# Key count by the comparison's sum, one-column operations on GpSimd, earlier token mask, reordered setup

## The diff under test

- Key count: the comparison of L1189 gets an `accum_out`, so that it sums what it writes into `cnt`; the reduce of L1192 and its semaphore go. The factor -1/BIG moves out of the comparison and of `steps`; -BIG comes in again through a new table `spare_big`, and the second comparison turns from `is_le` to `is_ge`.
- Norms: the epsilon addition (L1297, one column) moves from VectorE to GpSimd, into the item `rstd` ahead of the power. `mv` becomes a ring of two, with a wait of `bn_aggr` for the epsilon of the norm two before; GpSimd waits for the end of the norm two before.
- Flags: both tests (L1091, L1099) move from VectorE to GpSimd, as items 0.02 slot behind VectorE's absolute maximum.
- Token mask: from 1.47 slots (1.50 in stage 1's own table) ahead of its slot's start to 2.34.
- Setup: VectorE's memsets come first, then the tables from the constants, then the scales (new semaphore `scales_done`), then the masks and the key bias. ScalarE's Q and GpSimd wait for `scales_done`; SP's wait moves to its first mask load. The mask tables on TensorE and ScalarE come after their third item instead of their first.
- Due times: most entries of the tables change, mostly by less than 0.05 slot.

```diff
-OWN = {0: dict(max=0.09, rXT=-0.07, V=0.44, q0=-0.67, residual=3.23, ..., keys=-1.37, K=-1.19, XT=-1.45, ...
+OWN = {0: dict(max=0.11, rXT=0.06, V=0.46, q0=-0.92, residual=2.76, ..., keys=-1.65, K=-1.09, XT=-1.47, ...
...
-       1: dict(rL=0.11, ..., XT=-1.34, q0=-0.68, K=-0.79, keys=-0.67, PV=2.88, SM=-1.3, ...
+       1: dict(rL=0.13, ..., XT=-1.13, q0=-0.87, K=-0.77, keys=-0.69, PV=2.8, SM=-1.32, ..., TM=-2.34),
...
         if a == 0:
             put("DVE", n + o["seen0"], "seen0", b)
+            put("POOL", n + o["seen0"] + 0.02, "seen0", b)
...
-            put("POOL", n + o["SM"] - 0.20, "token mask", n)
+            put("POOL", n + o["TM"], "token mask", n)
...
-            once(ready_dve, 1)
-
             for kind, b in ORDER["SP"]:
...
                 elif kind == "mask":
+                    once(scales_done, 1)
...
             for step, it in enumerate(ORDER["PE"]):
-                if step == 1:
+                if step == 3:
                     make_tables()
...
                     _, n, h = it
                     a = att(n)
-                    once(ready_dve, 1)
+                    once(scales_done, 1)
...
+            dve.memset(half[:, :], -0.5)
+            dve.memset(ones_b[:, :], 1.0)
+            for i in range(3):
+                dve.memset(V16[i][:, :, DK:DK + 1], 1.0)
+                dve.memset(V16[i][:, :, DK + 1:32], 0.0)
+            dve.memset(mask_i[:, :], 0)
+            for i in range(2):
+                dve.memset(nmax[i][:, :], 0.0)
+                dve.memset(q0[i][:, :, :], 0.0)
             dve.wait_ge(consts_in, 16)
...
-            dve.tensor_scalar(steps[:, :], iota, -1.0 / BIG, None, ALU.mult)
+            dve.tensor_copy(steps[:, :], iota)
...
+            dve.tensor_scalar(spare_big[:, :], spare[:, :], -BIG, None, ALU.mult)
...
-            dve.tensor_scalar(CB[:, at:at + 8], CB[:, at:at + 8], DK2 ** -0.5, None, ALU.mult)
+            dve.tensor_scalar(CB[:, at:at + 8], CB[:, at:at + 8], DK2 ** -0.5, None, ALU.mult).then_inc(scales_done, 1)
+            dve.wait_ge(all_masks_in, 16)
+            dve.tensor_scalar(Pr[2][0:BATCH, P:2 * P], Pr[2][0:BATCH, 0:P].bitcast(I32), 0.0, -BIG, ALU.is_equal,
+                              ALU.mult).then_inc(bias_done, 1)
+            dve.wait_ge(masks_in, 16)
+            dve.tensor_scalar(whole(0), Pr[1][:, 0:P].bitcast(I32), 0.0, -BIG, ALU.is_equal,
+                              ALU.mult).then_inc(mask_whole, 1)
             dve.wait_ge(masks_turned, 1)
             dve.tensor_copy(key_bias[:, :], M[TILES - 1][:, 0:BATCH]).then_inc(ready_dve, 1)
...
-                    dve.tensor_scalar(ne[:, :], tile_of(it)[:, 0:P], spare_row[:, 0:1], -1.0 / BIG, ALU.not_equal,
-                                      ALU.mult).then_inc(tile_dve, 1)
+                    dve.tensor_scalar(ne[:, :], tile_of(it)[:, 0:P], spare_row[:, 0:1], 0.0, ALU.not_equal,
+                                      ALU.add, accum_out=cnt[:, :]).then_inc(tile_dve, 1)
                     dve.wait_ge(tile_dve, done("tile_dve", it))
-                    dve.tensor_reduce(cnt[:, :], ne[:, :], AX_X, ALU.add).then_inc(len_cnt, 1)
-                    dve.wait_ge(len_cnt, done("length", n))
                     dve.reciprocal(lval[:, :], cnt[:, :]).then_inc(len_val, 1)
                     dve.wait_ge(len_val, done("length", n))
-                    dve.tensor_scalar(ne[:, :], steps[:, :], cnt[:, 0:1], lval[:, 0:1], ALU.is_le,
+                    dve.tensor_scalar(ne[:, :], steps[:, :], cnt[:, 0:1], lval[:, 0:1], ALU.is_ge,
                                       ALU.mult).then_inc(len_row_done, 1)
...
-                            scalar=spare[:, half_of:half_of + 1], in1=chunks(k[:, half_of, :]), op0=ALU.mult,
+                            scalar=spare_big[:, half_of:half_of + 1], in1=chunks(k[:, half_of, :]), op0=ALU.mult,
...
-                    dve.bn_aggr(mv[:, :], stats[:, :]).then_inc(var_done, 1)
+                    i, m = AT["norm"][key], on_ring(mv, "norm", key)
+                    if i >= 2:
+                        once(eps_done, i - 1)
+                    dve.bn_aggr(m[:, :], stats[:, :]).then_inc(var_done, 1)
...
-                    dve.tensor_scalar(on_ring(rstd, "norm", key)[:, :], mv[:, 1:2], EPS, None,
-                                      ALU.add).then_inc(eps_done, 1)
...
             once(ready_act, 1)
-            once(ready_dve, 1)
+            once(scales_done, 1)
...
+                elif kind == "seen0":
+                    b = it[1]
+                    pool.wait_ge(abs0, done("batch", b))
+                    pool.tensor_scalar(seen0[lane(b)][:, :], absmax[lane(b)][:, :], 0.0, None,
+                                       ALU.is_gt).then_inc(seen0_done, 1)
...
                 elif kind == "rstd":
                     key = it[1:]
+                    pool.wait_ge(var_done, done("norm", key))
+                    i, r = AT["norm"][key], on_ring(rstd, "norm", key)
+                    if i >= 2:
+                        before = INDEX["norm"][i - 2]
+                        if scaled_by_act(before):
+                            pool.wait_ge(normed_act, done("norm_act", before))
+                        else:
+                            pool.wait_ge(normed, done("norm_end", before))
+                    pool.tensor_scalar(r[:, :], on_ring(mv, "norm", key)[:, 1:2], EPS, None,
+                                       ALU.add).then_inc(eps_done, 1)
                     pool.wait_ge(eps_done, done("norm", key))
```

More of the change, by code:

```diff
@@ L112, in wide @@
     return att(n) == WIDE
[L115 to L119, removed]
@@ L135 @@
-BROAD = dict(XT=-0.643, Q=-0.434, Q1=0.228, K=-0.368, K1=0.398, S=-0.06, S1=0.518, V=0.062, V1=0.856, TP=0.742,
-             TP1=1.098, PV=0.962, PV1=1.258, E3=1.51, sums=0.43, sums1=0.82, scale=0.148, scale1=0.244,
-             rXT=-0.054, rK=0.024, rQ=0.006, rV=0.066, rTP=0.012, rPV=0.102, max=-0.055, exp=0.172, rE3=-0.012,
-             LNe=0.442, LN3=0.09, rK1=-0.06, rQ1=-0.018, rV1=-0.012, rTP1=0.09, rPV1=-0.03, max1=-0.007,
-             exp1=0.208)
+NARROW = dict(XT=-1.2, TM=-2.02, SM=-1.29, K=-0.92, Q=-0.86, L=-0.38, V=0.3, CT=0.3, MT=0.86, PV=2.62, E1=3.2,
+              E2=3.6, E3=3.7, XF=4.48, F1=4.66, F2=4.88, seen0=-1.21, seen1=3.87, keys=-0.98, q0=-0.74,
+              mask_row=-0.18, residual=3.02, LN=3.4, T=1.5, H=0.5, rXT=-0.03, rCT=-0.04, rK=-0.03, rQ=0.01,
+              rL=0.11, rV=0.11, rMT=-0.01, rPV=0.03, rE1=0.05, rE2=0.05, rE3=0.03, rF1=0.01, rF2=0.05, max=0.12,
+              exp=0.12, LNe=0.27, LN3=0.08, LNf=0.05, rXF=0.07)
@@ L142 @@
+BROAD = dict(XT=-0.757, Q=-0.434, Q1=0.216, K=-0.404, K1=0.398, S=-0.048, S1=0.542, V=0.074, V1=0.7, TP=0.754,
+             TP1=1.11, PV=1.004, PV1=1.234, E3=1.51, sums=0.418, sums1=0.622, scale=0.202, scale1=0.49, rXT=0.066,
+             rK=-0.078, rQ=0.024, rV=-0.024, rTP=0.006, rPV=0.126, max=0.017, exp=0.25, rE3=0.006, LNe=0.472,
+             LN3=0.006, rK1=-0.018, rQ1=0.042, rV1=-0.102, rTP1=0.102, rPV1=0.03, max1=-0.085, exp1=0.202)
 SETUP = {"ln1b": ("BT", "ln1b"), "f0": ("BC", "f0"), "lnfb": ("BT", "lnfb"), "q2": ("BC", "q2"), "k2": ("BC", "k2"),
@@ L230, in make_orders @@
             put("DVE", n + o["seen1"], "seen1", b)
+            put("POOL", n + o["seen1"] + 0.02, "seen1", b)
         if a in XT_FOR_FF:
@@ L383, in build @@
         ones_b, steps = sb("ones_b", [P, P], BF16), sb("steps", [P, P], BF16)
-        half = sb("half", [P, 1])
+        half, spare_big = sb("half", [P, 1]), sb("spare_big", [P, 2])
         spare, own, q_rows = sb("spare", [P, 2]), sb("own", [P, 2]), sb("q_rows", [P, 4, 2])
```

69 lines of the change are left out of this document (26 added, 43 removed).

## What the kernel has to compute

```python
# block 0: self-attention (causal), then cross-attention, each masked by a length and by zero tokens
lengths = jnp.sum(energy[:, :, 0, :] != 0, axis=-1)          # from the first query's row
energy = jnp.where(cols[None, None, None, :] >= lengths[:, :, None, None], -jnp.inf, energy)
score = jax.nn.softmax(energy / jnp.sqrt(dk), axis=-1)
mask0 = 1.0 - jnp.all(x == 0, axis=2, keepdims=True)         # a flag per token
z = _mha(x, x, Wq1, Wk1, Wv1, mask0, causal=True)
x1 = _layernorm(x + z, ln1_g, ln1_b)
mask1 = 1.0 - jnp.all(x1 == 0, axis=2, keepdims=True)
z = _mha(x1, context, Wq2, Wk2, Wv2, mask1, causal=False)    # K and V of the context times mask1
x2 = _layernorm(x1 + z, ln2_g, ln2_b)                        # then a 256-wide feed-forward, third norm
# every norm: (x - mean) / sqrt(var + 1e-5) * g + b
```

## Baseline

| | us |
|---|---|
| median of 3 timed runs | 2408.44 |
| lowest, highest | 2404.12, 2409.41 |
| the profiled execution | 2405.55 |
| its span in the trace | 2403.8 |
| TensorE busy | 2345.7 (98%) |
| VectorE busy | 1541.7 (64%) |
| ScalarE busy | 1368.9 (57%) |
| GpSimd busy | 856.5 (36%) |

### Profiler output for the unedited kernel

How to read it: one execution, slowest core, us unless ns; L and a number is a source line. 1 busy time by engine, 2 the same in 40 slices (tenths; PEclk the granted TensorE clock), 3 DMA queues, 4 the chain that set the end, 5 groups by cost and what they waited for, 6 DMA issues and landing times.

```text
span 2403.8 us, 73575 instructions
## 1 busy us (share of the span) xinstructions
PE 2345.7 (98%) x30353; PEld 1975.7 (82%) x30353; DVE 1541.7 (64%) x3410; ACT 1368.9 (57%) x3238; POOL 856.5 (36%) x1444
## 2 busy tenths in 40 slices
PE   8999999999989999999998999999999899999998
PEld 6788888888778888888877888888887788888887
DVE  6886654446888664444688866444478886644446
ACT  4556655546556666554655666654465566655455
POOL 2464322223346432222334743222333463312232
PEclk9999999999999999999999999999999999999999
DMA  5300000000100000000010000000001000000000
GB/s 157 133 3 2 3 2 1 1 1 11 44 5 2 3 2 2 1 1 1 17 40 2 2 3 2 1 1 1 1 24 33 2 2 3 2 2 1 1 1 19
DMA packets 23789, 32.48 MB, mean 14 GB/s; under 512 B 2304, under 2 KB 22176, under 8 KB 23328
## 3 DMA queue, kind: packets, MB, share of 16 engines
q1 hardware_dynamic: 23456, 27.78, 3.6%
HBM read 23.57 MB, written 4.19 MB: 12 GB/s over the span
## 4 chain that ended last, share of the span: by engine, by line
PE 90%; POOL 3%; DVE 3%; issue 3%; ACT 1%; DMA 0%; SPq 0%; POOLq 0%; DVEq 0%; ACTq 0%
PE M L580 51%; PE SC L776 14%; PE M L586 10%; PE M L810 6%; PE SC L792 3%; PE M L827 3%; PE SC L624 2%; POOL Kx L1344 1%; DVE nmax L1223 1%; POOL seen_diag L1361 1%; POOL Y L1370 1%; POOL rstd L1376 0%; ACT Pr L973 0%; POOL q L1331 0%; ACT Qx L952 0%
## 5 line engine op out<-in xcount | busy, mean ns | idle before, releaser
L580 PE MATMUL M<-XT,W 128*128 128x128 f32 x4096 | 523.3, 277 | 0.0
L580 PEld LDWEIGHTS M<-XT,W 128*128 128x128 f32 x4096 | 490.6, 192 | 13.7 <-issue 3.3
L1223 DVE TENSOR_REDUCE nmax<-SC 128x8 f32<-128x1024 f32 x320 | 390.5, 1220 | 121.0 <-PE SC L776 120.2
L1344 POOL TENSOR_SCALAR Kx<-K,own,k_ones 128x128 f32<-128x128 f32 x640 | 289.0, 466 | 313.5 <-PE SC L776 225.6
L776 PE MATMUL SC<-Kx,Qx 32*128 32x128 f32 x5120 | 365.6, 280 | 14.9 <-DVE Kx L1202 8.8
L776 PEld LDWEIGHTS SC<-Kx,Qx 32*128 32x128 f32 x5120 | 317.4, 186 | 71.4 <-issue 59.9
L982 ACT ACTIVATE Pr<-SC 128x1024 f32<-128x1024 f32 x256 | 263.2, 1028 | 191.2 <-PE SC L776 191.2
L776 PE MATMUL SC<-Qx,Kx 32*128 32x128 f32 x5120 | 371.6, 283 | 0.1
L1376 POOL TENSOR_TENSOR rstd<-rstd,half 128x1 f32<-128x1 f32 x256 | 171.7, 671 | 502.4 <-DVE rstd L1297 500.5
L776 PEld LDWEIGHTS SC<-Qx,Kx 32*128 32x128 f32 x5120 | 310.4, 186 | 2.9 <-issue 2.4
L952 ACT ACTIVATE Qx<-M,q_bias,q_scale 128x128 f32<-128x128 f32 x640 | 241.1, 460 | 122.5 <-PE M L580 120.9
(11 more groups left out here) (144 smaller groups left out, 4091.4 us busy)
## 6 DMA issues: line engine op xcount, KB each, us to landing
X<-x SPq DMA_DIRECT2D x32, 128.0 KB, 2.2
c_in<-ctx_in SPq DMA_DIRECT2D x32, 128.0 KB, 2.2
out<-X SPq DMA_DIRECT2D x32, 128.0 KB, 1.7
RV<-row_vec SPq DMA_DIRECT2D x1, 2304.0 KB, 8.7
W<-w_k SPq DMA_DIRECT2D x5, 256.0 KB, 4.0
W<-w_q SPq DMA_DIRECT2D x5, 256.0 KB, 4.1
W<-w_v SPq DMA_DIRECT2D x5, 256.0 KB, 3.9
W<-w_f SPq DMA_DIRECT2D x1, 1024.0 KB, 6.4
```

The costliest lines, as they stand in the source:

```text
L580: last = pe.matmul(dst, a, b, start=(k == 0), stop=(k == len(lhsTs) - 1))
L1223: dve.tensor_reduce(nm, SC[h][:, :].rearrange("p (g c t) -> p g c t", c=KC, t=P), AX_X, ALU.max, negate=True).then_inc(maxima, 1)
L1344: last = pool.tensor_scalar(kx[:, half_of, c * P:(c + 1) * P], k[:, c * P:(c + 1) * P], own[:, half_of:half_of + 1], k_ones[:, half_of, c: ...
```

## On the chip

Run time went down by 1.0%.

The changed kernel takes 2382.00 us (median of 20 runs, 2381.09 to 2383.2, and one disturbed run of 2418.66 with a granted clock of 0.948), the kernel before 2407.12 beside it (2402.36 to 2410.33). The ratio is 0.9896, 95% interval 0.9889 to 0.9902: 25.1 us or 1.04% less. The forecast was 2383.0, in 2367 to 2398: 22.4 us less than the profiled execution of the kernel before. The profiled spans are 2379.7 and 2403.8 us, so the two traces differ by 24.1.

What follows compares the result with a forecast made beforehand. TensorE was taken as the bound, busy 2345.7 of 2403.8 us, leaving 58.1 to win. Terms -3.0 - 2.3 - 0.4 - 8.3 - 9.5 + 1.0 + 0.15 = -22.4 from 2405.6 gave 2383; range 2367 to 2398.

Steps and rivals of the forecast that it cites:

- Setup, -3.0: Kernel start: tables and scales ready sooner, so length rows reach TensorE at about 11.4 us, not 14.42; -3.0 us.
- Clock, -2.3: Stretch of 19.6 to 26.2 us: with earlier scores TensorE's granted clock stays at 1.00 instead of 0.50; -2.3 us.
- start chains: Two later waits in the start, each shortened by 0.2 us through VectorE's shorter chain; -0.4 us.
- Token mask, -8.3: Stages 0 and 1: TensorE's 9.8 us of waits for GpSimd's mask diagonal go, 85% of it staying won; -8.3 us.
- Key count: VectorE's chain from length rows to keys: one reduce goes, accumulator output adds 0.10, saving 0.22 us in each of 64 slots.
- Keys and maxima, -9.5: Five TensorE waits a round for VectorE's keys and maxima, four in the first, each shrink by 0.5 us; -9.5 us.
- rival A: The waits change places: TensorE gives back at VectorE's maxima and keys what it gains at the mask; 2394 us, chance 0.18.
- Epsilon and flags, 0.47 of the 0.69 us a slot: Stages 0 and 1: one-column operations moved to GpSimd relieve VectorE of 0.47 us a slot, 0.69 with the count.
- Orders, 0 (-1 to +6): Queue orders from the new due times: most items move under 0.05 slot, so no effect; 0, bounds -1 and +6 us.
- Contention, +1.0: VectorE and GpSimd: an allowance for GpSimd's new short operations holding VectorE up; +1.0 us.
- rival C: Slower: GpSimd's new short operations hold VectorE up, decided from about 0.3 us each; 2416 us, chance 0.08.
- Signs named in advance: Profile checks: idle per round 4 to 6 us, TensorE busy within 3 us of before, length operand first among waits.

Runs made afterwards that it cites:

- setup alone: The kernel before with only the new setup order and its semaphore: 2402.21 us, ratio 0.9982 to the kernel before.
- the added reduce: The changed kernel plus an unused 128x128 reduce on VectorE behind each slot's second row maximum: 2383.48 us, +1.5.
- before with count: The kernel before with only the key count summed by the comparison: 2393.40 us, ratio 0.9947 to the kernel before.
- before with count, mask: The kernel before with two parts, the key count summed by the comparison and the earlier token mask: 2394.30 us, ratio 0.9941.
- after without due times: The changed kernel with the old due times, the token mask's own early one kept: 2388.28 us, +6.3 against the changed kernel.
- after without mask: The changed kernel with the token mask put back to 0.20 slot ahead of its product: 2396.43 us, +14.4 against the changed kernel.
- after without count: The changed kernel with the key count again by its own reduce behind a plain comparison: 2402.78 us, +20.8 against the changed kernel.
- before with mask: The kernel before with only the token mask made earlier, 2.34 slots ahead instead of 1.50: 2412.27 us, ratio 1.0020.

## Looking back

### Why the prediction was right, and where it was not

The time came out a microsecond from the forecast, in its own range. Part of that closeness is the base: 22.4 us were forecast from the profiled 2405.55, and 25.1 were measured from the median 2407.12. The terms didn't come out as well as their sum.

- **Setup, -3.0: right.** Length rows start at 11.28 (11.4 was said, 14.42 before). K and Q begin 2.8 us earlier, at the same half rate (3.77 us), and the mask tables fell into Q's wait (9.16 to 10.4).
- **Clock, -2.3: right in size to a microsecond for the profiled executions, wrong in its reason and too small for the medians.** The 6.6 us at half rate are gone, some 3.3 us of matmuls; the third scores are 6.54 us earlier, where setup, clock and start chains together had been put at 5.7. The cause given was the earlier scores alone. In the profiles setup alone kept a slow stretch, and the count alone had none under the old setup. Over all runs the kernel before takes 2409.7 us at a mean granted clock of 0.996, 2407.1 at 0.997 and 2405.3 at 0.998 (medians of 16, 19 and 14 runs), some 2.2 us for each thousandth. The changed kernel runs at 0.999 or 1.000, so the clock is worth some 5 us of the 25.1 (an estimate, 0.0022 at that rate).
- **Token mask, -8.3: the wait went as said, the price was wrong.** The step that failed is "VectorE ends 0.69 earlier per slot, about as much as TensorE gains, so most stays", applied to the mask as a term of its own. Removed alone the wait is worth -5.2 us (the kernel gets slower), with the count 0 (-0.9), and in the finished kernel 14.4.
- **Key count: the mis-sized term.** 0.33 us a chain, not 0.22: the accumulator's output adds nothing to the distance of dependent instructions, where 0.10 was put. The profile shows two instructions, as the Trainium skill has it (VectorE: DVE Perf Modes, "Two Vector instructions with no wait between them"); the price drawn from it, 0.17 saved, does not agree with the 0.33. And the chain was weighed as a third of VectorE's relief, 3 of 9.5 us, when it was worth 13.7 alone and 20.8 in the end, of which in the traces 4.4 each time are TensorE's busy time, most of it the clock.
- **Keys and maxima, -9.5: wrong as a statement on waits.** They were to shrink by 0.5 each; keys did, maxima and "issue" grew, 17.7 to 19.7 in sum. The gain is there nonetheless. I read it so: the mask's wait had stood in the same slot, and once it was gone, TensorE came up against VectorE again, just earlier. This is rival A's mechanism without its price, because the chain on VectorE had itself become shorter.
- **Epsilon and flags, 0.47 of the 0.69 us a slot: nearly nothing.** 2.6 us at most. VectorE's 88% was taken as the measure; the added reduce shows that 0.27 us a slot outside the chain is almost free. The 0.19 per norm was mis-sized too: the instruction behind the epsilon never waited for it, so it was worth 0.06 us in stage 0 and nothing in stage 1. On GpSimd an epsilon takes 404 ns on average and not 240 (a flag test 224 or 218), which nobody waits for as long as the mask is out of its way.
- **Orders, 0 (-1 to +6): wrong in sign and importance,** 6.3 us in the finished kernel. They were not small where it counts: in stage 0 the keys move by 0.28 slot, the length operand by 0.25, the residual by 0.47. Neither they nor the mask pay alone: the new order puts the X transposition behind the mask product, which costs its cover if the mask is late.
- **Contention, +1.0:** VectorE's centring went from 485 to 515 ns, its keys from 543 to 549; rival C did not occur. VectorE is busy 1499.7 us, not 1480: the centring accounts for 256 x 0.03 = 8 of these 20. The rest is two more errors, one against the other: put back, the epsilons add 14.8 us of busy time and not 256 x 0.154 = 39, and the reduce adds 23.5 where 12 were counted.
- **Signs named in advance.** Idle time per round was to be 4 to 6 us and is 7.25. TensorE's busy time was to stay within 3 us and fell by 8.5: 3.3 is the clock, the other 5 I could not attribute. The length operand is first among the waits over the whole kernel (8.5), but in the round's list it is second.

So the sum held by luck, because two errors cancelled: the count was credited with less than a quarter of its worth, the mask and VectorE's load with what belonged to the count and to the pairing of mask and due times. Seen by parts added alone the change is worth 4.9 - 5.2 + 13.7 + 1.5 = 14.9 us, seen by parts removed 20.8 + 14.4 + 6.3 + 2.6 = 44 and the setup; the whole is 25.1. In order it reads more simply: setup and count bring 18.6 if they add up; early mask, epsilon and flags on top bring nothing (2388.3); the due times then bring 6.3. The due times without the early mask instead make it 2396.4. Parts that relieve the same slot in series need each other, and no single number is the worth of one.

The distance between mask products in stage 1 (start of the first to start of the eighth, from TensorE's instructions) says the same without the start. A star marks a round in which the trace has a stretch at half clock, which costs some 1.5 us:

| kernel | round 2 | round 3 | round 4 |
|---|---|---|---|
| before | 67.5 | 67.5 | 67.5 |
| before with count | 66.3 | 66.3 | 66.3 |
| before with count, mask | 66.4 | 66.4 | 66.3 |
| after without due times | 66.1 | 66.1 | 66.1 |
| changed | 65.8 | 65.9 | 65.8 |
| after without mask | 68.0 | 69.5* | 68.0 |
| after without count | 68.2 | 69.7* | 69.9* |
| before with mask | 70.0* | 68.7 | 70.2* |

What stays open: why the early mask gives time away without the count, 1.2 us in a round even where the clock stays whole (that TensorE runs into the row maximum is shown, not that this must lose more than it gains); and which of the due times carries the 6.3 us. Neither was tried apart.

### What to carry to other kernels

Price an instruction by its place: ask of each one on the second busiest engine whether it lies between what the bounding engine delivers and what it next waits for, and whether the next instruction waits for its result. Here 0.33 us inside the chain was paid in full in every slot of stage 1, 0.27 behind it cost almost nothing, and an epsilon that nobody on its engine waited for delayed its successor by 0.08 of its 0.15 us, whatever the busy share says. And when a list of waits shows two engines that release the bounding one in the same slot, count them as one wait with two causes: test the pair, since removing either alone can give nothing or lose time.

### What the runs showed of the hardware

- An accumulator output on VectorE shows as a read of 80 ns behind the operation, but the next dependent instruction starts 0.38 us after the comparison's start, as it does behind a plain one (703.66 - 703.28).
- On VectorE an instruction that doesn't wait for the one ahead starts before that has ended: the centring 0.08 us behind the start of an epsilon of 0.15 (699.82 - 699.74).
- GpSimd's one-column operations vary. The epsilon took 0.51 us beside VectorE's centring (changed kernel, 1009.02) and 0.22 with VectorE idle (1006.52), 404 ns on average over 256; the flag test 0.22.
- TensorE's granted clock fell to one half in mid-kernel too. In the kernel before with the mask TensorE was busy for 0.31 us of 696 to 698, and the clock was 0.50 from 699 to 702; in the changed kernel without count it was 0.50 from 1284 to 1287, behind a wait of 1.7 us. Not each such wait was followed by it: in the changed kernel without mask TensorE waited 1.63 us at 698.4, and the clock stayed at 1.00 to 702.
- These stretches go with the scatter between runs. In each kernel whose runs differ by two thousandths or more the longer ones tend to have the lower mean granted clock (the kernel before and setup alone, above), and the changed kernel, with 0.999 or 1.000 in 19 of its 20 runs, scatters by 2 us in these where the kernel before scatters by 8.
